# Second MLP layer of a graph network on eight cores: three fp32r products in place of one float32 product in 13 groups, and new orders of the stages

### What is the reference?

```python
x = layernorm(x + attention(x, W, adj))                  # layer 0, 4 heads of 32
x = layernorm(x + neighbours(x, W, adj, bias))           # layer 1
# layer 2; rows are tokens, 64 x 128 = 8192 of them, 128 features, 256 hidden
agg = einsum('nm,bmd->bnd', A_hat, x).reshape(-1, 128)
h = relu(batchnorm(agg @ W1.T + b1, g1, be1))
out = batchnorm(h @ W2.T + b2, g2, be2)                  # h @ W2.T is the second MLP layer
x = layernorm(x + out)
x = layernorm(x + graph_and_lstm_windows(x, adj))        # layer 3
```

### What does the change do?

For groups 3 to 15, the second half (k = 1) of the input of the second MLP layer is split. GpSimd casts it to fp32r (hid_hi), VectorE subtracts that from the value and keeps the rest as fp32r (hid_lo). TensorE adds three products: high weights with the high part, low weights with the high part, high weights with the low part. The product of both low parts is left out. The first half, and both halves of groups 0 to 2, stay full float32 products. The weights are split once on GpSimd. ScalarE, ahead of overwriting a split input, waits for the subtraction and not for the product.

Further, the tables of all stages have new orders (filling, turn, drain and TAIL, on every engine; the same entries overall, with the start of the repeated turn moved among them). Some semaphores are merged: idle_set into pool_setup, w_l1_loaded and mlp1_loaded into l1_mlp1_loaded, lstm_w_loaded into rest_loaded. The load of lstm_w now also waits for the four loads counted by rest_loaded.

```diff
+SPLIT_B = tuple((g, 1) for g in range(3, G))
...
+        hid_hi, hid_lo = (sb(f"hid_{part}", [128, BUFS_B, T], F32R, side="right", scope=work_b) for part in ("hi", "lo"))
+        w2t_hi, w2t_lo = (sb(f"w2t_{part}", [128, HID, D], F32R, side="right", scope=work_b) for part in ("hi", "lo"))
+        hid_high, hid_low = sem("hid_high"), sem("hid_low")
+
+        def splits_below(g, k):
+
+            return sum(s < (g, k) for s in SPLIT_B)
...
+        def split_hidden(dve, g):
+
+            for k in range(HID):
+                if (g, k) in SPLIT_B:
+                    n = splits_below(g, k)
+                    need(dve, hid_high, n + 1)
+                    dve.tensor_tensor(hid_lo[:, n % BUFS_B, :], hid[:, g % BUFS_B, k, :],
+                                      hid_hi[:, n % BUFS_B, :].bitcast(F32), ALU.subtract).then_inc(hid_low, 1)
...
                 g = t.group(0)
                 cols = ds(g * T, T)
+                split_hidden(dve, g + 1)
                 need(dve, mlp_mm, g + 1)
...
 
             sp.wait_ge(relu_done, 1)
-            sp.dma_start(lstm_w[:].rearrange("k n s g -> k (n s g)"), io["lstm_w"]).then_inc(lstm_w_loaded, 16)
+            sp.wait_ge(rest_loaded, 16 * REST_LOADS)
+            sp.dma_start(lstm_w[:].rearrange("k n s g -> k (n s g)"), io["lstm_w"]).then_inc(rest_loaded, 16)
 
         def second_layer_gpsimd(pool):
             pool.memset(mean_w[:], 1.0 / D).then_inc(mean_set, 1)
             for k in range(HID):
                 bn_rstd_pool(pool, k)
+            pool.wait_ge(rest_loaded, 16 * REST_LOADS)
+            pool.tensor_copy(w2t_hi[:], w2t[:]).then_inc(late_split, 1)
+            pool.wait_ge(late_split, 5)
+            pool.tensor_tensor(w2t_lo[:], w2t[:], w2t_hi[:].bitcast(F32), ALU.subtract).then_inc(late_split, 1)
+            for n, (g, k) in enumerate(SPLIT_B):
+                if n >= BUFS_B:
+                    need(pool, mlp_mm, SPLIT_B[n - BUFS_B][0] + 1)
+                need(pool, relu_done, g * HID + k + 1)
+                pool.tensor_copy(hid_hi[:, n % BUFS_B, :], hid[:, g % BUFS_B, k, :]).then_inc(hid_high, 1)
 
...
         def relu_of(act, g):
 
-            need(act, mlp_mm, g + 1 - BUFS_B)
             for k in range(HID):
+                if (g - BUFS_B, k) in SPLIT_B:
+                    need(act, hid_low, splits_below(g - BUFS_B, k) + 1)
+                else:
+                    need(act, mlp_mm, g + 1 - BUFS_B)
                 if g < AHEAD_B:
                     act.wait_ge(bn_ready[k], 1)
                 act.activation(hid[:, g % BUFS_B, k, :], wide[k][:, ds(g * T, T)], ACT.Relu,
...
                 for k in range(HID):
+                    if (g, k) in SPLIT_B:
+                        n = splits_below(g, k)
+                        pe.wait_ge(late_split, 6)
+                        need(pe, hid_low, n + 1)
+                        parts = (w2t_hi[:, k, :], w2t_lo[:, k, :]), (hid_hi[:, n % BUFS_B, :], hid_lo[:, n % BUFS_B, :])
+                        for i, (w, x) in enumerate(((0, 0), (1, 0), (0, 1))):
+                            mm = pe.matmul(out, parts[0][w], parts[1][x], start=(k == 0 and i == 0),
+                                           stop=(k == HID - 1 and i == 2))
+                        continue
                     need(pe, relu_done, g * HID + k + 1)
                     mm = pe.matmul(out, w2t[:, k, :], hid[:, p, k, :], start=(k == 0), stop=(k == HID - 1))
```

The new orders are cut here to the turn of TensorE and to the end of VectorE's drain:

```diff
         TURN_PE = (
-            ("attend", 1), ("neighbours", -3), ("aggregate", -5), ("scores", 4), ("scores", 5), ("transpose", 3),
-            ("queries", 2), ("attend", 2), ("keys", 2), ("scores", 6), ("aggregate", -4), ("attend", 3),
-            ("transpose", 4), ("mix", -5), ("aggregate", -3), ("scores", 7), ("hidden", -3), ("aggregate", -2),
-            ("mix", -4), ("attend", 4), ("transpose", 5), ("mix", -3), ("values", 2), ("mix", -2), ("transpose", 6))
+            ("mix", -8), ("attend", 0), ("transpose", 1), ("values", 1), ("aggregate", -6), ("scores", 3),
+            ("mix", -7), ("attend", 1), ("transpose", 2), ("mix", -6), ("aggregate", -5), ("neighbours", -3),
+            ("queries", 2), ("scores", 4), ("attend", 2), ("transpose", 3), ("scores", 5), ("keys", 2),
+            ("aggregate", -4), ("scores", 6), ("attend", 3), ("transpose", 4), ("mix", -5), ("hidden", -3),
+            ("aggregate", -3))
...
         DRAIN_DVE = (
...
-            ("late_weights", 0), ("hidden_stats_0", 16), ("hidden_stats_1", 16), ("hidden_sums", 0),
-            ("hidden_sums", 1), ("hidden_norm", 0), ("hidden_norm", 1))
...
+            ("hidden_stats_1", 15), ("early_sums", 1), ("hidden_stats_0", 16), ("hidden_stats_1", 16),
+            ("hidden_sums", 0), ("hidden_sums", 1), ("hidden_norm", 0), ("late_weights", 0), ("hidden_norm", 1))
```

More of the change, by code:

```diff
@@ L233, in set_up_gpsimd @@
         def set_up_gpsimd(pool):
-            pool.memset(idle_operand[:], 0.0).then_inc(idle_set, 1)
+            pool.memset(idle_operand[:], 0.0).then_inc(pool_setup, 1)
             pool.memset(ident[:], 0.0).then_inc(pool_setup, 1)
@@ L240, in set_up_gpsimd @@
             pool.memset(zero_wide[:], 0.0).then_inc(pool_setup, 1)
-            pool.wait_ge(pool_setup, 5)
+            pool.wait_ge(pool_setup, 6)
             pool.affine_select(out=ident[:], in_=ident[:], compare_op=ALU.not_equal, fill=1.0, base=0,
@@ L263, in set_up_tensor @@
         def set_up_tensor(pe):
-            pe.wait_ge(idle_set, 1)
+            pe.wait_ge(pool_setup, 1)
             keep_clock(pe, bank[0], CLOCK_SETUP)
@@ L371, in build @@
-            ("q_full", 2), ("x1_high_1", -1), ("probs_high", 4), ("sums_out", -3), ("exp", 5), ("hidden_out_0", -3),
-            ("hidden_out_1", -3), ("exp", 6), ("probs_high", 5), ("sums_out", -2), ("x2_apply", -2))
+            ("sums_out", -7), ("hidden_out_1", -4), ("exp", 2), ("probs_high", 1), ("v_first", 1), ("sums_out", -6),
+            ("x2_apply", -3), ("probs_high", 2), ("exp", 3), ("v_second", 1), ("agg_high", -3), ("q_high", 2),
+            ("x1_high_0", -1), ("sums_out", -5), ("probs_high", 3), ("exp", 4), ("k_high", 2), ("x1_high_1", -1),
@@ L373, in build @@
+            ("q_full", 2), ("probs_high", 4), ("sums_out", -4), ("exp", 5), ("hidden_out_0", -3))
         TURN_DVE = (
[L374 to L377, removed]
@@ L378, in build @@
-            ("hidden_stats_0", -4), ("max", 3), ("v_left", 1), ("attention_scale", 1), ("probs_low", 2),
-            ("attention_out", 1))
+            ("x2_stats", -3), ("x2_moments", -3), ("attention_scale", 0), ("x1_stats", -1), ("attention_out", 0),
+            ("probs_low", 1), ("hidden_stats_1", -5), ("x1_moments", -1), ("max", 3), ("attention_scale", 1),
+            ("v_left", 1), ("attention_out", 1), ("hidden_stats_0", -4), ("probs_low", 2), ("agg_low", -3),
+            ("max", 4), ("attention_scale", 2), ("probs_low", 3), ("attention_out", 2), ("max", 5), ("k_low", 2),
@@ L380, in build @@
+            ("attention_scale", 3), ("max", 6), ("second_sum", -2), ("probs_low", 4), ("attention_out", 3))
         TURN_POOL = (
-            ("x1_low_0", -2), ("x1_biased", -3), ("xt_high", 2), ("q_low", 1), ("x1_low_1", -2), ("first_sum", -1),
-            ("x2_rstd", -3), ("xt_low", 2), ("x1_rstd", -1), ("x1_apply", -1), ("v_third", 1))
+            ("x1_low_1", -2), ("xt_high", 2), ("q_low", 1), ("first_sum", -1), ("x2_rstd", -3), ("xt_low", 2),
+            ("x1_rstd", -1), ("x1_apply", -1), ("x1_low_0", -1), ("x1_biased", -2), ("v_third", 1))
@@ L401, in build @@
[L401 to L405, removed]
@@ L406, in build @@
-            ("mix", 12), ("aggregate", 14), ("attend", 20), ("transpose", 21), ("mix", 13), ("values", 6),
-            ("mix", 14), ("transpose", 22))
+            ("scores", 14), ("transpose", 12), ("values", 4), ("aggregate", 4), ("attend", 11), ("transpose", 13),
+            ("aggregate", 5), ("mix", 4), ("scores", 15), ("queries", 5), ("attend", 12), ("transpose", 14),
+            ("aggregate", 6), ("mix", 5), ("neighbours", 0), ("scores", 16), ("attend", 13), ("transpose", 15),
+            ("scores", 17), ("aggregate", 7), ("mix", 6), ("attend", 14), ("keys", 5), ("scores", 18), ("mix", 7),
@@ new lines, in build @@
+            ("aggregate", 8), ("attend", 15), ("transpose", 16), ("hidden", 0), ("aggregate", 9), ("attend", 16),
+            ("transpose", 17), ("mix", 8), ("values", 5), ("scores", 19), ("mix", 9), ("attend", 17),
+            ("transpose", 18), ("aggregate", 10), ("scores", 20), ("neighbours", 1), ("queries", 6), ("attend", 18),
+            ("transpose", 19), ("scores", 21), ("aggregate", 11), ("keys", 6), ("mix", 10), ("mix", 11),
+            ("scores", 22), ("attend", 19), ("transpose", 20), ("aggregate", 12), ("hidden", 1), ("aggregate", 13))
@@ L408, in build @@
         FILL_ACT = (
[L409 to L412, removed]
+            ("weights_high", 0), ("k_high", 0), ("q_high", 0), ("v_first", 0), ("exp", 0), ("v_second", 0),
@@ L413, in build @@
```

(105 more changed lines are left out.)

75 lines of the change are left out of this document (9 added, 66 removed), and 66 rows, old and new, of tables (DRAIN_ACT, DRAIN_DVE, DRAIN_POOL, FILL_POOL).

### Where does the old version spend its time?

How to read it: one execution, slowest core, us unless ns; L and a number is a source line. 1 busy time by engine, 2 the same in 40 slices (tenths; PEclk the granted TensorE clock), 3 DMA queues, 4 the chain that set the end, 5 groups by cost and what they waited for, 6 DMA issues and landing times.

```text
span 351.9 us, 9525 instructions; the slowest of 8 cores (349.9 to 351.9 us)
## 1 busy us (share of the span) xinstructions
PE 340.3 (97%) x2827; PEld 292.0 (83%) x2827; DVE 291.0 (83%) x1430; ACT 301.4 (86%) x762; POOL 234.3 (67%) x367
## 2 busy tenths in 40 slices
PE   8999989999999999999999999999999998999994
PEld 3787979999998999999999899999764447679994
DVE  3889989989999999999999999988675346357766
ACT  2779989999999999999999999996769854778774
POOL 8496979999888988889888897889610004700133
PEclk9999999999999999999999999999999999999997
DMA  3167665455463454634646446100007000000001
GB/s 97 45 161 177 157 157 130 112 129 123 105 166 91 124 131 123 168 90 123 150 105 151 105 96 140 44 2 1 1 3 238 0 0 2 1 2 1 0 2 60
DMA packets 18468, 30.91 MB, mean 88 GB/s; under 512 B 3825, under 2 KB 5234, under 8 KB 18290
## 3 DMA queue, kind: packets, MB, share of 16 engines
q1 hardware_dynamic: 18274, 30.12, 34.4%
q10 hardware_dynamic: 144, 0.20, 0.2%
HBM read 11.43 MB, written 0.52 MB: 34 GB/s over the span
## 4 chain that ended last, share of the span: by engine, by line
PE 88%; DVE 4%; ACT 4%; issue 2%; DMA 1%; POOL 1%; POOLq 0%; DVEq 0%; ACTq 0%; SPq 0%
PE bank L1269 20%; PE bank L1296 11%; PE bank L1307 8%; PE bank L694 8%; PE bank L1385 7%; PE bank L911 7%; PE bank L1341 4%; PE bank L1428 4%; PE bank L927 4%; PE bank L99 3%; PE bank L1326 3%; PE bank L1323 2%; PE bank L1374 2%; PE bank L875 1%; PE bank L1324 1%
## 5 line engine op out<-in xcount | busy, mean ns | idle before, releaser
L1542 ACT ACTIVATE work_a<-work_a 128x128 f32<-128x128 f32 x256 | 81.9, 399 | 2.2 <-DVE work_a L1721 2.1
L1721 DVE CUSTOM_DVE_ANT_0 work_a<-bank,mask 128x128 f32<-128x128 f32 x256 | 58.8, 285 | 1.5 <-issue 1.4
L1296 PE MATMUL bank<-w_l,work_a 128*128 128x128 f32 x384 | 52.9, 275 | 0.3 <-ACT work_a L1502 0.3
L1296 PEld LDWEIGHTS bank<-w_l,work_a 128*128 128x128 f32 x384 | 48.8, 191 | 0.9 <-ACT work_a L1502 0.6
L1633 DVE SCALAR_TENSOR_TENSOR probs_lo<-bank,probs_hi 128x512 f16<-128x512 f32 x64 | 43.4, 678 | 1.9 <-ACT probs_hi L1496 1.8
L1496 ACT ACTIVATE probs_hi<-bank 128x512 f16<-128x512 f32 x64 | 38.7, 605 | 2.5 <-PE bank L1307 1.4
L1307 PE MATMUL bank<-ident,work_a 128*128 128x128 f32 x256 | 39.5, 277 | 0.4 <-DVE probs_lo L1633 0.3
L1385 PE MATMUL bank<-k_head,q_pairs 128*128 128x256 f32 x224 | 35.3, 287 | 1.2 <-DMA q_pairs<-q_parts 1.2
L1828 POOL TENSOR_TENSOR work_a<-work_a,neg_half_wide 128x4 f32<-128x4 f32 (+1 forms) x34 | 33.3, 979 | 2.7
L1502 ACT COPY work_a<-bank 128x384 f32<-128x384 f32 x64 | 30.7, 482 | 4.3 <-PE bank L1269 3.9
L1385 PEld LDWEIGHTS bank<-k_head,q_pairs 128*128 128x128 f32 x224 | 31.6, 189 | 2.6 <-DMA q_pairs<-q_parts 1.6
(11 more groups left out here) (209 smaller groups left out, 1038.1 us busy)
## 6 DMA issues: line engine op xcount, KB each, us to landing
q_pairs<-q_parts SPq DMA_DIRECT2D x56, 128.0 KB, 2.3
k_head<-k_parts SPq DMA_DIRECT2D x56, 128.0 KB, 2.4
work_a<-in_xt SPq DMA_DIRECT2D x16, 256.0 KB, 3.3
work_a<-in_x SPq DMA_DIRECT2D x16, 256.0 KB, 4.0
k_head<-k_parts SPq DMA_DIRECT2D x56, 64.0 KB, 2.0
lstm_w<-in_lstm_w SPq DMA_DIRECT2D x1, 2048.0 KB, 10.0
out<-fin SPq DMA_DIRECT2D x2, 192.0 KB, 2.1
wqkv<-in_wqkv ACTq DMA_DIRECT2D x1, 192.0 KB, 3.8
```

The source lines that it names most:

```text
L1296: mm = pe.matmul(z_bank(y)[:, b * D:(b + 1) * D], agg3[:, b % 2, k * N:(k + 1) * N], w_l1[:, k, :], start=(k == 0), stop=(k == 2))
L1542: e = act.activation(scores[:, b % 2, cols], scores[:, b % 2, cols], ACT.Exp, bias=neg_max[:, b % 2, h:h + 1], scale=-1.0)
L1721: op = dve.tensor_tensor_reduce(scores[:, b % 2, cols], (S0, S1)[b % 2][:, cols], mask[:], -1.0, 3.0e38, ALU.add, ALU.min, neg_max[:, b % ...
```

### What were the times without the change?

| what | before |
|---|---|
| time, median of 3 runs | 354.8 us (353.04 to 403.86) |
| profiled execution: its own time | 353.65 us |
| profiled execution: span of the slowest core | 351.9 us |
| spans of the 8 cores | 349.9 to 351.9 us |
| TensorE (PE) busy | 340.3 us, 97% |
| ScalarE (ACT), VectorE (DVE), GpSimd (POOL) busy | 301.4, 291.0, 234.3 us |
| chain that ended last, share of PE | 88% |
| of that, the second MLP layer (L694) | 8% |

### What happened to the run time?

The kernel needs nearly the same time, 0.38% more.

The kernel became slower: 354.87 us (median of 20 runs, 354.1 to 398.93) against 353.51 us before (median of 20 runs, 352.85 to 403.86). The ratio is 1.0038, 95% interval 1.0028 to 1.0048, so 1.36 us more (0.4%), and not 2.5 us less. The ratios leave out a few disturbed executions, those near 400 us; one of them was among the first three runs of before, so their median of 354.8 us lay above that of the twenty.

What follows compares the result with a forecast made beforehand. TensorE was taken to bound the second layer; 2.1 us from the split and 0.4 us from idle time made 2.5 us off 354.8 us, so 352.3 us was predicted, range 349.5 to 355 us.

Steps and rivals of the forecast that it cites:

- 0.4 us from the new orders: Beginning, drain and last part hold 1.7, 1.5 and 5.3 us of TensorE idle time; 0.4 us of it counted as won.
- The new orders do the same work.: All stages: orders leave work unchanged; in the attention stage TensorE is busy 222.8 of 225 us, so little to win.
- the danger of the orders in the repeated turn: Turn, repeated some nine times: a 0.4 us wait each, while the split saves nothing; 354.8 + 3.6 = 358.4 us.
- 13 x (0.865 - 0.70) = 2.1 us: Second layer: 13 of 32 full float32 products of 0.865 us become three products taking 0.70 us, saving 2.1 us.
- is up to two groups ahead: Second layer: with three buffers ScalarE's lead was expected to hide the split's added 0.61 + 0.69 us per group.
- VectorE's other load: Second layer, per group: VectorE's 0.69 us subtraction beside 0.70 us of statistics, 1.39 us, within TensorE's 1.56 us.
- The base: Whole kernel before the change: 354.8 us, the time from which the forecast subtracted its 2.5 us.

### Why was the prediction wrong?

The prediction was 2.5 us less, of which 2.1 us from the split and 0.4 us from the new orders; the kernel took 1.36 us more (353.51 to 354.87 us).

**The main cause.** In the new filling order of GpSimd a memset of 3.5 us runs while VectorE wants to scale the adjacency matrix. VectorE is held until the memset ends: the scaling took 0.28 to 0.52 us on the eight cores before and 3.17 us on all of them after. All that VectorE feeds comes late. With one wait added, so that the memset starts after the scaling and all orders stay, the ratio of the changed kernel to the kernel before went from 1.0038 to 0.9977, 2.2 us less. With that memset moved one entry forward in GpSimd's filling table of the kernel before, and nothing else changed, that kernel took 1.4 us more (1.0040). With the memset cut into eight pieces, VectorE got in between two of them on five cores and not on three, in one execution; the three held cores were 2.6 us longer.

**The step that failed: "The new orders do the same work."** From this the prediction looked at TensorE's idle time alone for what the orders could change, and counted 0.4 us of it as won. The work is the same, but a duration is not a property of an instruction alone: a VectorE instruction that meets a GpSimd one can take eleven times as long, as the scaling did (3.17 for 0.28 us). With the split alone the ratio was 0.9973, with split and new orders 1.0038, so the orders cost 0.65%, 2.3 us, and the hold is nearly all of it. Without the hold the ratio was 0.9977, no better than the split alone, so the 0.4 us counted as won is not to be seen either. The prediction looked for the danger of the orders in the repeated turn, where a wait would count nine times. It lay in the filling, once. Elsewhere the orders won and lost small amounts. By the mean start times of the transposes of the attention probabilities, the lag behind the kernel before grows from 2.6 us at the third batch to 4.1 us at batch 24, shrinks to 3.4 us at batch 56 (batches counted from 0), and is 2.61 us where the second layer begins; with the wait added the layer begins at 261.83 us, as before (261.79 us). What follows the second layer is 0.39 us shorter.

**TensorE's order** made it worse, but is no cause of its own. With the transpose of the matrix placed ahead of the next scores, TensorE had nothing to do during the hold and waited 1.87 us. Exchanging the two gave back 1.2 us with the hold in place and nothing measurable without it (ratios of 0.9964 and 0.9977, intervals overlapping).

**The split: the mechanism was right, its size was not.** "13 x (0.865 - 0.70) = 2.1 us" became 0.95 us when the split was made alone (ratio 0.9973, interval 0.5 to 1.4 us less). In the trace after, the three products of a split input do take 0.70 us, and the layer is 1.3 us shorter. The rest was lost at its start, where the prediction said that with three buffers ScalarE "is up to two groups ahead" and the latency hidden. At the start it is not ahead. The chain of waits after, on core 2, from VectorE's last batch norm constant to the first split product:

```profile
264.68 0.71 DVE bn_fin L596
265.41 5.05 ACT work_b L676 x7
271.16 0.70 DVE hid_lo L619
272.00 0.93 PE bank L726 x3
...
278.45 0.70 PE bank L726 x3
279.16 0.86 PE bank L730 x2
```

The first split input is the eighth that ScalarE writes. It writes the second to the eighth in 5.05 us, then come GpSimd's cast (0.62 us) and VectorE's subtraction (0.70 us). At the pace of before (0.865 us a product) TensorE wants it 7 x 0.865 = 6.05 us after its start, at 265.20 + 6.05 = 271.25 us; it begins at 272.00 us, 0.75 us late. From there the pace is the one forecast: 0.70 us for the three products of a split input and 0.86 us for a full one, as the last two lines show.

Part of this late start is a second, shorter hold of VectorE by GpSimd. The split has GpSimd subtract the weights while VectorE computes the last batch norm constant, which ScalarE needs for its second write. GpSimd and VectorE on core 2 after, then VectorE before:

```profile
264.63 0.73 POOL L651 TENSOR_TENSOR w2t_lo<-w2t,w2t_hi 128x256 fp32r<-128x256 f32 x1
```

```profile
264.68 0.70 DVE L596 SCALAR_TENSOR_TENSOR bn_fin<-bn_fin,bn_tmp,bn1p 128x1 f32<-128x1 f32 x1
```

```profile
262.42 0.22 DVE L592 SCALAR_TENSOR_TENSOR bn_fin<-bn_fin,bn_tmp,bn1p 128x1 f32<-128x1 f32 x1
```

It takes 0.69 to 0.70 us on every core after and in the kernel with the split alone, 0.22 us on every core before, and ends with the subtraction. ScalarE's second write starts 1.17 us after its first where it started 0.72 us after it. So an estimate from these rows is that 0.45 us of the 0.75 us comes from this hold, and the rest from the cast and the subtraction behind a producer that is not ahead yet. The loss and its parts were read from the traces; no run took them away.

**VectorE's other load.** The 1.39 us of statistics and subtraction in a group, and GpSimd's cast, were no limit: after the start TensorE waits for neither.

**The base.** 354.8 us was the median of three runs, that of twenty is 353.51 us. This alone put the predicted time 1.3 us too high. It did not change the direction. The measured 354.87 us lies just inside the stated range of 349.5 to 355 us, but by luck: on the base of 353.51 us the same range would have ended at 353.7 us, and nothing in the reasoning stood for what made the kernel slower.

### What carries over to other kernels?

Before an order is changed, list the VectorE instructions that read and write SBUF alone and the long GpSimd instructions, and see which pairs the new order brings together. A length that differs between two executions of the same instruction, and that ends with an instruction of the other engine, is the sign; it was in the profile before, in the mask that took 0.80 us on core 2 and 0.23 us on four other cores. Here a wait for the last such instruction ahead of the long memset cost GpSimd 0.70 us of idle time and bought 2.2 us. For an added stage behind a producer, reckon the first item apart from the steady pace: the producer's lead is not there yet.

### What did the runs show of the hardware?

- VectorE, held by GpSimd, delays everything behind it, and the records hide it: the held instructions carry start times of 17.85, 18.05 and 18.79 us and lengths of 3.17, 2.97 and 2.23 us, all ending near 21 us. A look at the ends, not the lengths, shows the hold.
- Memsets of GpSimd back to back do not reliably let VectorE in between. With eight of 128x512 in place of one of 128x4096, it got in after 0.64 us on five cores and waited 3.44 us, to the end of the eighth, on three. Nor did it get in ahead of a memset that follows a subtraction: with the memset moved forward in the kernel before, the scaling on core 1 is recorded from 17.09 us, within GpSimd's subtraction of 16.33 to 17.61 us, and ends at 21.13 us, with the memset of 17.55 to 21.06 us.
- Instructions with one input in PSUM and one in SBUF were not held: in the kernel after, the five of the masked scores (L1757) that start between 11.00 and 13.30 us take their usual 0.28 to 0.29 us, within a memset from 10.92 to 14.43 us.
- A VectorE TENSOR_TENSOR with both inputs in SBUF (the low part of the weights, 128x256) took 0.41 us before, with GpSimd idle, and 1.29 us after, when GpSimd's subtraction of 14.96 to 16.07 us ran beside it. The Trainium skill, page "SBUF — State Buffer", section "Who interferes with whom", says that two SBUF inputs contend with a GpSimd instruction that reads SBUF; these rows agree. What this hold costs in the end was not tried, but the run with the added wait shows its size at the third batch. On core 0 the low part took 0.47 us, and the third batch's transposes came 5.32 us after the first's; on the seven others it took 1.29 to 1.30 us, and they came 5.85 to 5.87 us after. At the end nothing of it is to be seen: core 0 had a span of 349.1 us, the others 348.5 to 349.9 us.
- An instruction of one element per partition is held too: the last batch norm constant (128x1, inputs in SBUF) took 0.70 us in place of 0.22 us beside GpSimd's subtraction of the weights, on every core.
